# Half-turn work one unit earlier, stack copies ahead of the row copies, and layer-1 rows in partitions 32 to 95 with five copies

## The edit

The half-turn product and its split move one unit ahead on VectorE and ScalarE. In SyncE's queue the loads of the half-turn operands and the four stack copies of a step stand ahead of the row copies. The output rows of layer 0 are permuted so that the 64 rows for layer 1 lie in partitions 32 to 95; the order in which layer 1 takes them is turned by 16 rows, so that one of the four groups wraps around, where two did. Sums are taken of all 128 rows, and the two parts that are wanted are copied out. The weights are permuted to match.

```diff
-TURN_AT = 2
+TURN_AT = 1
...
-        act0 = [sb(f"act0_{b}", [HID, N]) for b in range(2)]
+        act0 = [sb(f"act0_{b}", [P, N]) for b in range(2)]
...
-        HID_DMAS = [1, 2, 1, 2]
+        HID_DMAS = [1, 1, 2, 1]
...
                 for h in range(NHT):
-                    s, q = h // 2, h % 2
-                    for dst, src, rows_ in (((0, 0, F),) if q == 0 else
-                                            ((0, HALFTURN, HALFTURN), (HALFTURN, 0, HALFTURN))):
-                        rows_sb = act0[b][F * s + src:F * s + src + rows_, :]
+                    first = HALFTURN * (h + 1) % HID
+                    for dst, src, rows_ in (((0, first, F),) if first + F <= HID else
+                                            ((0, first, HID - first), (HID - first, 0, F - HID + first))):
+                        rows_sb = act0[b][HID0 + src:HID0 + src + rows_, :]
...
                 if c + 2 < NB:
                     load_base(c + 2, j)
-                if c + 1 < NB:
-                    spread_hidden(c + 1, j)
                 if c + 3 < NB:
                     load_turn(c + 3, j)
                 if c + 2 < NB:
                     copy_stack(c + 2, j)
+                if c + 1 < NB:
+                    spread_hidden(c + 1, j)
...
-                nc.scalar.activation(act0[b][0:HID, :], out0[0:HID, :], ACT.Relu,
-                                     bias=b0_sb[0:HID, 0:1]).then_inc(act0_ready, 1)
+                nc.scalar.activation(act0[b][:, :], out0[:, :], ACT.Relu,
+                                     bias=b0_sb[:, 0:1]).then_inc(act0_ready, 1)
...
-                    wait(act, pooled0_done, k)
+                    act.wait_ge(act0_ready, k + 1)
+                    wait(act, pooled0_done, k * 2)
...
-                    a = nc.scalar.activation(out0[HID:P, c], out0[HID:P, c], ACT.Relu, bias=b0_sb[HID:P, 0:1],
-                                             accum_out=sums0[HID:P, s:s + 1])
+                    a = nc.scalar.activation(out0[:, c], out0[:, c], ACT.Relu, bias=b0_sb[:, 0:1],
+                                             accum_out=sums0[:, s:s + 1])
...
-                    nc.scalar.copy(pooled0[HID:P, bass.ds(k * BS, BS)], sums0[HID:P, :]).then_inc(pooled0_done, 1)
+                    for part in (slice(0, HID0), slice(HID0 + HID, P)):
+                        nc.scalar.copy(pooled0[part, bass.ds(k * BS, BS)], sums0[part, :]).then_inc(pooled0_done, 1)
```

More of the change, by code:

```diff
@@ L14 @@
 CTX = 16
+HID0 = 32
 T1 = 512
@@ L344, in _ @@
             sp.wait_ge(zeroed, 1)
-            sp.dma_start(pooled0[0:CTX, :], dense).then_inc(wtop_in, 16)
+            sp.dma_start(pooled0[HID0:HID0 + CTX, :], dense).then_inc(wtop_in, 16)
             sp.dma_start(bt1[:, :], btop1).then_inc(wtop_in, 16)
@@ L362, in step @@
                     copy_stack(c + 2, j)
+                if c + 1 < NB:
+                    spread_hidden(c + 1, j)
             steps(sp, step)
             sp.wait_ge(zeroed, 2)
-            sp.dma_start(wt1a[0:CTX, :], wtop1[HID + O:HID + O + CTX, :]).then_inc(wtop_in, 16)
-            sp.dma_start(wt1a[HID:P, :], wtop1[0:HID, :]).then_inc(wtop_in, 16)
+            sp.dma_start(wt1a[HID0:HID0 + CTX, :], wtop1[HID + O:HID + O + CTX, :]).then_inc(wtop_in, 16)
+            sp.dma_start(wt1a[0:HID0, :], wtop1[0:HID0, :]).then_inc(wtop_in, 16)
+            sp.dma_start(wt1a[HID0 + HID:P, :], wtop1[HID0:HID, :]).then_inc(wtop_in, 16)
             sp.dma_start(wt1b, wtop1[HID:HID + O, :]).then_inc(wtop_in, 16)
@@ L620, in open_top1 @@
             def open_top1(s):
-                pe.wait_ge(wtop_in, 16 * 8)
-                pe.wait_ge(pooled0_done, NB * (s + 1) // 2)
+                pe.wait_ge(wtop_in, 16 * 9)
+                pe.wait_ge(pooled0_done, NB * (s + 1))
                 for m in (2, 3, 0, 1):
@@ L767, in _ @@
             steps(act, step)
-            act.wait_ge(wtop_in, 16 * 8)
+            act.wait_ge(wtop_in, 16 * 9)
             def top(s, layer):
@@ L808 @@
     hq = np.arange(NHT)
-    hidden = F * (hq // 2)[None, :] + (i[:, None] + HALFTURN * (hq % 2)[None, :]) % F
+    hidden = (i[:, None] + HALFTURN * (hq + 1)[None, :]) % HID
     chunk = hidden[:, :, None] * F + field[:, None, :]
@@ L814 @@
     ids = a["ids"].reshape(NB, 4, 4, F).transpose(3, 1, 0, 2).reshape(P, NB * 4)
-    W0T = a["L0_rec_W0"].T
+    rows0 = np.concatenate([np.arange(HID, HID + HID0), np.arange(HID), np.arange(HID + HID0, O)])
+    W0T = a["L0_rec_W0"].T[:, rows0]
     W1T = a["L0_rec_W1"].T
@@ L826 @@
         "w1": W1T[chunk],
-        "b0": a["L0_rec_b0"].reshape(O, 1),
+        "b0": a["L0_rec_b0"][rows0].reshape(O, 1),
         "b1": a["L0_rec_b1"].reshape(O, 1),
```

## The computation

```python
def _cin_layer(h, x0, W, b):
    z = jnp.einsum('bhd,bmd->bhmd', h, x0).reshape(bsz, H * M, d)
    out = jnp.einsum('bcd,oc->bod', z, W) + b[None, :, None]
    return jax.nn.relu(out)
out0 = _cin_layer(e, e, W0, b0)
next_hidden, direct0 = out0[:, :64, :], out0[:, 64:, :]
direct1 = _cin_layer(next_hidden, e, W1, b1)
z = jnp.sum(jnp.concatenate([direct0, direct1], axis=1), axis=-1)
h = jnp.concatenate([z, dense_ctx], axis=1)
h = jnp.maximum(h @ W_top1 + b_top1, 0.0)
h = jnp.maximum(h @ W_top2 + b_top2, 0.0)
y = h @ W_top3
```

## Baseline

| | before |
|---|---|
| time, median of 3 runs | 2381.66 us (2379.29 to 2382.44) |
| profiled execution: time, span | 2376.79 us, 2375.0 us |
| mean granted clock of TensorE | 0.973 |
| TensorE matmul busy | 2197.2 us (93%) |
| VectorE busy | 2030.8 us (86%) |
| ScalarE busy | 1292.2 us (54%) |
| GpSimd busy | 791.0 us (33%) |
| share of the chain of waits: SyncE's queue, TensorE, DMA | 45%, 42%, 7% |

### One profiled run, no edit

The page is one execution under the profiler, slowest core; times in us unless marked ns, Lnnn a source line. Parts: engine busy times, 40 slices in busy tenths (PEclk is TensorE's granted clock), DMA queues, the critical chain, the costliest instruction groups (busy, mean ns, idle before and its releaser), DMA issues.

```text
span 2375.0 us, 24387 instructions
## 1 busy us (share of the span) xinstructions
PE 2197.2 (93%) x6536; PEld 1225.0 (52%) x6536; DVE 2030.8 (86%) x842; ACT 1292.2 (54%) x4689; POOL 791.0 (33%) x325
## 2 busy tenths in 40 slices
PE   2999999999999999999999999999999999999999
PEld 1455555555555555555555555555555555555554
DVE  2898888898888898888898898889998898888883
ACT  1366465465465565565565565565565565565564
POOL 4334334334334234234244244243244244242000
PEclk8999999999999999999999999999999999999999
DMA  6576566666666666666666666666766765665640
GB/s 178 154 167 142 151 154 146 159 154 147 159 144 151 164 145 151 164 136 154 169 136 153 170 132 152 164 140 155 174 136 152 171 135 148 172 136 151 158 87 19
DMA packets 165073, 351.77 MB, mean 148 GB/s; under 512 B 24737, under 2 KB 86433, under 8 KB 164866
## 3 DMA queue, kind: packets, MB, share of 16 engines
q1 hardware_dynamic: 156802, 342.61, 60.7%
q0 software_dynamic: 8192, 8.40, 1.4%
HBM read 187.34 MB, written 12.59 MB: 84 GB/s over the span
## 4 chain that ended last, share of the span: by engine, by line
SPq 45%; PE 42%; DMA 7%; ACT 3%; issue 3%; DVE 0%; POOL 0%; ACTq 0%; POOLq 0%
PE out L536 38%; SPq L310 32%; DMA stack<-turn_lo 7%; SPq L323 5%; SPq L268 4%; SPq L266 3%; ACT act L701 3%; PE out L598 2%; PE out L644 1%; DMA hid<-act 0%; POOL gathered L397 0%; DMA gathered<-table,idx_now 0%; DVE prods L442 0%; ACTq L700 0%; PE out L633 0%
## 5 line engine op out<-in xcount | busy, mean ns | idle before, releaser
L536 PE MATMUL out<-prods,w_sb 128*128 128x512 f32 (+1 forms) x3072 | 1413.2, 608 | 65.9 <-DVE prods L442 42.0
L442 DVE TENSOR_TENSOR prods<-rot,hid 128x4096 f32<-128x4096 f32 x256 | 1132.0, 4422 | 227.0 <-issue 125.1
L686 ACT CAST prod_hi<-prods 128x2048 fp32r<-128x2048 f32 (+2 forms) x320 | 512.9, 1603 | 873.2 <-PE out L536 574.1
L536 PEld LDWEIGHTS out<-prods,w_sb 128*128 128x128 f32 x3072 | 592.0, 196 | 752.8 <-issue 684.0
L397 POOL DMA_INDIRECT gathered<-table,idx_now x256 | 635.9, 2484 | 94.7 <-issue 72.0
L464 DVE TENSOR_TENSOR prod_lo<-prods,prod_hi 128x2048 fp32r<-128x2048 f32 (+2 forms) x320 | 612.4, 1914 | 52.1 <-ACT prod_hi L686 52.1
L384 POOL COPY idx_now<-rows 128x4 int32 (+1 forms) x64 | 154.3, 2410 | 1276.9 <-DMA xs<-gathered 1261.4
L536 PE MATMUL out<-prod_hi,w_hi 128*128 128x512 f32 (+1 forms) x1088 | 456.3, 495 | 0.0
L536 PE MATMUL out<-prod_hi,w_lo 128*128 128x512 f32 (+1 forms) x1088 | 340.0, 389 | 0.0
L536 PE MATMUL out<-prod_lo,w_hi 128*128 128x512 f32 (+1 forms) x1088 | 339.7, 388 | 0.0
L723 ACT ACTIVATE out<-out,b_sb 128x64 f32<-128x64 f32 x1024 | 294.8, 291 | 13.3 <-PE out L536 8.4
(11 more groups left out here) (38 smaller groups left out, 126.3 us busy)
## 6 DMA issues: line engine op xcount, KB each, us to landing
rot<-xs SPq DMA_DIRECT2D x256, 512.0 KB, 6.3
hid<-act SPq DMA_DIRECT2D x128, 512.0 KB, 7.8
hid<-act SPq DMA_DIRECT2D x256, 256.0 KB, 7.7
base<-xs SPq DMA_DIRECT2D x64, 512.0 KB, 6.6
xs<-gathered SPq DMA_DIRECT2D x64, 128.0 KB, 6.0
stack<-turn_hi SPq DMA_DIRECT2D x128, 64.0 KB, 2.5
stack<-turn_lo SPq DMA_DIRECT2D x128, 64.0 KB, 2.4
gathered<-table,idx_now POOLq DMA_INDIRECT x256, 5.4
```

What stands on the lines that cost most here:

```text
L442: nc.vector.tensor_tensor(out_ap, tiles[:, :, :].rearrange("p (a t) n -> p a t n", a=2), factor.to_broadcast([P, NT, N]).rearrange("p (a t ...
L536: return nc.tensor.matmul(acc[:, at_col:at_col + z.shape[-1]], w, z, start=start, stop=stop)
L686: nc.scalar.copy(prod_hi[slot][:, c], split_prod[sslot].rearrange("p t n -> p (t n)")[:, c]).then_inc(hi_ready, 1)
```

## Measured

New time over old: 0.947, so faster.

The kernel with the change takes 2255.72 us (median of 4 runs, 2253.61 to 2256.6), against 2382.05 us for the kernel before on the same chip. The ratio is 0.947, with a 95% interval of 0.9453 to 0.9486.

What follows compares the result with a forecast made beforehand. The prediction took a loop through SyncE's queue as the bound, with TensorE waiting for stack copies behind the row copies. Its sum was 2381.7 - 101 (stack wait gone) + 20 (more product wait), about 2300 us, range 2262 to 2338.

Steps and rivals of the forecast that it cites:

- the first cause: SyncE's queue: six row copies take 12.4 us to issue ahead of the stack copies TensorE waits for, 109.6 us over 64 blocks.
- The wait for the stack copies: TensorE before the next layer-0 unit: the steady part of its wait, about 101 us, was expected to go entirely.
- The clock: TensorE's clock: the prediction gave it no term in 2381.7 - 101 + 20.
- The wait for the products: TensorE's wait for layer 1's products, 42.0 us before: to grow by 0.3 us a step through jitter, 20 us in all.
- The five copies: SyncE's row copies: five for six shorten the issue a little, behind the copy that counts; no separate size given.
- The other partitions: Part of the slower case: first row copy, read from other partitions, lands over 1.6 us later each step; slower given 0.04.
- The next loop: act0 1.1 us, first row copy 7.8, product 4.4, TensorE to next act0 20.0: 33.3 us, about what TensorE's work asks.
- The slower side: First row copy lands over 1.6 us later each step, product wait takes all back, near 2390 us; slower given 0.04.

## Afterwards

### Why the prediction was wrong

The prediction said 2300 us, 2262 to 2338; measured were 2255.7 us. The direction was right, and so was the first cause, but the size was wrong by 44 us.

The main cause of the measured outcome is the order of the queue together with the earlier half-turn work: these two alone take the kernel from 2383.5 us (its median beside the experiments) to 2225.8 us, more than the whole change does. They act in two ways. TensorE no longer waits for the stack copies (109.6 us before, 9.6 after), and without this idle time its clock no longer falls (TensorE busy for 2197.2 us before and 2142.1 after, with the same matmuls).

- The wait for the stack copies. The prediction let all of the steady part, 101 us, go. It measured 100.0 us. Right, and for the reason given: the copies had stood in the queue behind 12.4 us of row copies and now go out before them.
- The clock. This is the step that failed: the prediction put it at nothing, as it is missing from the sum "2381.7 - 101 + 20". It took TensorE's work as a constant, and its idle time as all there was to win. The mean granted clock of 0.973 was in the trace of before, and so were two lengths of the same 37 matmuls of a step, 13.15 us and 14.85 us; I had not asked what made the difference. With six products of constants (98 us of work in all) put into the wait, and the wait's path left as it was, all of these pieces took 13.15 to 13.17 us, the clock rose to 0.994, and the kernel took 2330.2 us against 2383.5. So some 53 us are the price of the idle time in clock, on top of the idle time itself; the two profiles of before and after give 55.1 us less busy time. With the measured terms the sum is 2381.7 - 100.0 + 31.5 - 55.1 = 2258.1 us, near the 2255.7 us measured. "Loop structure matters more than you think" in the Trainium skill's page TensorE: Matmul & The Clock Gate says that matmuls behind a long wait for a DMA run at the low clock. The trace agrees in kind, with a granted clock of 0.50 behind a wait of only 1.56 us, but the drop came in 29 of 59 steps, and in the step looked at some 1.3 us after TensorE had begun again. The Trainium skill's page Perfetto Trace Analysis, section Matmul Optimizations, puts it so: "The matmul engine dynamically scales power based on utilization, so it's important that matmuls execute back-to-back in batches." By that rule the time would have come out lower than 2300 us, and it did.
- The wait for the products. The prediction let it grow by 20 us and laid that to jitter. It grew by 31.5 us, and not through jitter: with the new order, the earlier half-turn work and the old rows in six copies it was 44.4 us, near the 42.0 of before. The five-copy form costs it: 85.8 us against 44.4 with the rows in partitions 0 to 63, 73.5 against 34.2 in partitions 32 to 95.
- The five copies. The prediction took them for a small help "behind the copy that counts". With the new order this form, which also starts the groups at other rows, costs 40 to 42 us, since the first copy lands 0.63 to 0.65 us later, and put into the old order together with the other partitions it left the kernel at 2393.3 against 2383.5 us. Perfetto Trace Analysis of the Trainium skill, section DMA Optimizations, says that splitting copies into smaller ones may let some start sooner. Here the first row copy has 512 KB in both forms, and it is its landing that differs, 7.26 us with six copies and 7.89 us with five; no run shows whether that is the same effect.
- The other partitions. The prediction feared that reading from them would delay the first row copy. They won 10 to 13 us, together with ScalarE's sums over 128 rows.
- The next loop. The prediction put it at 33.3 us a step: act0, the first row copy, the product, and TensorE's work to the next act0. With the new order and the earlier half-turn work alone the chain ran through just these and took 33.4 us a step, with the whole change 33.9.
- The slower side. It needed the first row copy over 1.6 us later. That happened in another kernel: with the order of the queue changed and the half-turn work left where it was, the stack copies held the queue for 2.7 us, the first row copy started 1.7 us after act0 was complete, and the kernel took 2404.5 us.

### What to carry to other kernels

Look up the granted clock in the stretch behind a wait before pricing it: an idle time of TensorE in a loop may cost a second time, in the clock of the work behind it (here 0.8 us a step beside 1.6 us of wait), and equal pieces of the chain with two different lengths give this away. In a queue that issues in order, put copies whose data is ready early ahead of the wait for late data, and see to it that they are ready by then: the order without the earlier half-turn work was slower than no change. Fewer and larger copies are no gain by themselves where one copy of a burst is waited for; measure the landing of that one.

### What was unexpected of the hardware

- An idle time of about 1.6 us in each step brought the lower clock in about half of the steps (29 of 59 pieces of 37 matmuls took 14.8 or 14.85 us), between 388 and 1,320 us in exactly every second one. The drop began only when TensorE had been busy again for 0.5 to 1.7 us (1247.73 to about 1249 in the step looked at). What decides between the steps stays open. The waits for the products in the kernel after, 1.06 us in the step looked at, brought none in the steady part.
- The time in which the queue stands in an issue did not stay with its copy: with five row copies in place of six, in the old order, it fell from 12.2 to 10.3 us in them and rose from 2.7 to 4.9 us in the two loads behind them.
- The first copy of 512 KB took 7.26 us in the chain with six row copies and 7.89 us with five, from the same partitions. Whether the size of the copies behind it or the rows at which the groups start make the difference stays open.
